# Gate and up tiles as two steps, with attention work placed by beats of eight matmuls

## The diff under test

The GU step is split into a `G` and a `U` step of eight matmuls each, on the same two banks as before. A generator `chunk(c)` yields after every eight matmuls (a beat; a `proj` of 16 has two beats, the second without matmuls of its own). Attention slots stand at every third beat, `x2T` steps at the beat after a slot's beat, and the `norm` step of a slot one beat after the slot. In the order of ScalarE the tanh belongs to `G`, in that of VectorE both products belong to `U`. The prologue keeps its order; the last chunk has no slots.

```diff
@@ class Attn @@
             if k < NU:
                 put("softmax", u, sb)
             if 0 <= k - 1 < NU:
-                put("norm", u - 1)
+                self.due = u - 1
+
+        def settle(self):
+            if self.due is not None:
+                put("norm", self.due)
+                self.due = None
@@ def gu(c, m) @@
-        put("GU", c, m, next_pair())
+        pb = next_pair()
+        put("G", c, m, pb)
+        yield
+        put("U", c, m, pb)
         nxt = c * HC + m + NWGU - 1
         if c * HC + m > 0 and nxt < NCK * HC:
             put("wgu", nxt)
+        yield
@@ the chunks @@
-    for c in range(NCK - 1):
-        att = Attn(c + 1, (5,))
-        pos, due = [0.0], [0.0]
-
-        def step(w):
-            pos[0] += w
-            while not att.done() and pos[0] > due[0]:
-                att.slot()
-                due[0] += 1.45
+    def chunk(c):
         for m in range(HC):
-            gu(c, m)
-            tick(2)
-            step(1.0)
+            yield from gu(c, m)
...
             if m in (17, 20):
-                t = 0 if m == 17 else 1
-                proj(c + 1, t)
-                tick(2)
-                step(1.0)
...
+                yield from project(c + 1, 0 if m == 17 else 1)
         for t in range(NTC):
-            for _ in down(c, t):
-                tick()
-                step(0.5)
-            if t == 0:
-                while not att.done():
-                    att.slot()
+            yield from down(c, t)
             if t < 2:
-                proj(c + 1, t + 2)
-                tick(2)
+                yield from project(c + 1, t + 2)
+
+    def project(c, t):
+        put("proj", c, t, next_pair())
+        yield
+        later(3, lambda: put("out1", c, t))
+        later(4, lambda: between.append(("x2T", c, t)))
+        if t < 2:
+            later(4, lambda: put("x0", c, t + 2))
+            later(9, lambda: put("bias", c, t + 2))
+        yield
+
+    between = []
+    for c in range(NCK - 1):
+        att = Attn(c + 1, (5,))
+        for beat, _ in enumerate(chunk(c)):
+            if beat % 3 == 0 and not att.done():
+                att.slot()
+            elif between and beat % 3 == 1:
+                put(*between.pop(0))
+            tick()
+            if beat % 3 == 1:
+                att.settle()
+        assert att.done()
         flush()
+        while between:
+            put(*between.pop(0))
@@ TensorE @@
-                    for a in range(2):
-                        claim(("GU", c, m), b + a)
-                        group(bank(b + a)[:, 0:CT], ...)
+                    claim(("GU", c, m), b + a)       # a = 0 for G, 1 for U
+                    group(bank(b + a)[:, 0:CT], ...)
```

More of the change, by code:

```diff
@@ L103, in __init__ @@
         def __init__(self, c, banks):
-            self.u0, self.banks, self.k = NU * c, banks, 0
+            self.u0, self.banks, self.k, self.due = NU * c, banks, 0, None
         def done(self):
@@ L207, in make_order @@
             if m in (17, 20):
-                t = 0 if m == 17 else 1
-                proj(c + 1, t)
-                tick(2)
-                step(1.0)
-                later(4, lambda c=c, t=t: put("x0", c + 1, t + 2))
-                later(9, lambda c=c, t=t: put("bias", c + 1, t + 2))
-        for t in range(NTC):
-            for _ in down(c, t):
-                tick()
-                step(0.5)
-            if t == 0:
-                while not att.done():
-                    att.slot()
-            if t < 2:
-                proj(c + 1, t + 2)
-                tick(2)
+                yield from project(c + 1, 0 if m == 17 else 1)
+        for t in range(NTC):
+            yield from down(c, t)
+            if t < 2:
+                yield from project(c + 1, t + 2)
[18 more added lines that the diff above has]
+            if beat % 3 == 1:
+                att.settle()
+        assert att.done()
         flush()
+        while between:
+            put(*between.pop(0))
     c = NCK - 1
     for m in range(HC):
-        gu(c, m)
-        tick(2)
+        for _ in gu(c, m):
+            tick()
     for t in range(NTC - 1):
@@ L248, in psum_of @@
         return (step[-1],)
-    if kind in ("S", "proj", "GU"):
+    if kind in ("S", "proj"):
         return (step[-1], step[-1] + 1)
+    if kind in ("G", "U"):
+        return (step[-1] + (kind == "U"),)
     if kind == "down":
@@ L273, in use_of @@
         return (kind, step[1])
-    if kind in ("Q", "proj", "x2T", "GU"):
+    if kind in ("Q", "proj", "x2T"):
         return (kind, step[1], step[2])
+    if kind in ("G", "U"):
+        return ("GU", step[1], step[2])
     return ("down", step[1], step[2])
@@ L303, in build_program @@
     place = places(order)
-    pair = {use_of(s): s[3] for s in order if s[0] in ("proj", "GU", "down")}
+    pair = {use_of(s): s[3] for s in order if s[0] in ("proj", "G", "down")}
     sbank = {s[1]: s[2] for s in order if s[0] == "S"}
@@ L548, in tensor_program @@
                     mm.then_inc(full[7], 1)
-                elif kind == "GU":
+                elif kind in ("G", "U"):
                     _, c, m, b = step
                     gm = c * HC + m
-                    if m == 0:
+                    a = 0 if kind == "G" else 1
+                    if m == 0 and a == 0:
                         t.wait_ge(free[7], got(("x2T", c, NTC - 1), 7))
-                    t.wait_ge(d_wgu[gm % NWGU], 16 * (gm // NWGU + 1))
+                    if a == 0:
+                        t.wait_ge(d_wgu[gm % NWGU], 16 * (gm // NWGU + 1))
                     x = xbuf((c + 1) % 2)
-                    for a in range(2):
-                        claim(("GU", c, m), b + a)
-                        group(bank(b + a)[:, 0:CT],
-                              [(wgu_sb[:, gm % NWGU, a, k, :], x[:, k, :])
-                               for k in range(DC)], full[b + a])
+                    claim(("GU", c, m), b + a)
+                    group(bank(b + a)[:, 0:CT],
+                          [(wgu_sb[:, gm % NWGU, a, k, :], x[:, k, :])
+                           for k in range(DC)], full[b + a])
                 elif kind == "down":
@@ L681, in vector_program @@
                     ).then_inc(free[7], 1)
-                elif kind == "GU":
+                elif kind == "U":
                     _, c, m, b = step
@@ L792, in scalar_program @@
                     square("LN2", step[1], step[2], down_rb(step[1], step[2]))
-                elif kind == "GU":
+                elif kind == "G":
                     _, c, m, b = step
```

## What the kernel has to compute

```python
q = x @ q_w.T                                  # 16 heads of 64
k, v = split(x @ kv_w.T)                       # one head of 64 each
attn = softmax(q_h @ k.T * 0.125) per window of 256
x = layernorm(x + concat_h(attn @ v) @ proj_w.T + proj_b)
h = silu(x @ wg.T) * (x @ wu.T)                # wg, wu: int8 / 127, (3072, 1024)
x = layernorm(x + h @ wd.T)                    # wd: int8 / 127, (1024, 3072)
```

## Where the time went without the edit

| | |
|---|---|
| median of 3 runs (lowest, highest) | 801.72 us (801.2, 889.12) |
| profiled execution: its own time, span of its slowest core | 796.66 us, 795.1 us |
| spans of the eight cores | 789.9 to 795.1 us |
| TensorE (PE) busy | 728.0 us, 92% of the span |
| VectorE (DVE), ScalarE (ACT), GpSimd (POOL) busy | 414.9, 253.2, 125.8 us |
| chain of waits that ended last: PE, DVE, ACT, issue | 70%, 14%, 7%, 6% |
| one softmax row maximum (L644, DVE) | 1,215 ns |
| one exponential (L774, ACT), its accumulator read | 472 ns, 203 ns |
| one multiplication of the division (L656, DVE), one copy out of bank 7 (L663) | 313 ns, 686 ns |
| granted TensorE clock by core | 0.976 to 0.984 |

### Its profile

One profiled execution on the slowest core, in us unless ns is written; L12 is line 12 of the kernel. 1 busy time (PEld: TensorE's weight loads), 2 busy tenths in 40 slices (PEclk: granted clock), 3 DMA queues, 4 the chain that ended last, 5 costly groups with the idle time before them and its releaser, 6 DMA issues.

```text
span 795.1 us, 12160 instructions; the slowest of 8 cores (789.9 to 795.1 us)
## 1 busy us (share of the span) xinstructions
PE 728.0 (92%) x4072; PEld 338.1 (43%) x4072; DVE 414.9 (52%) x821; ACT 253.2 (32%) x763; POOL 125.8 (16%) x205
## 2 busy tenths in 40 slices
PE   5985787999999899899998999899998999999996
PEld 3342343444444344344444444344443444444442
DVE  0568474477777332577777232677775233333222
ACT  1543342344454011344443111444542111111112
POOL 6004000111311201112212111113013002111000
PEclk8998899999999999999999999999999999999999
DMA  8999010333313301533332010733232003444011
GB/s 121 171 192 402 2 54 1 123 142 117 124 55 107 104 27 54 185 107 133 107 119 87 34 54 26 230 115 132 81 106 106 28 28 132 160 151 143 25 54 53
DMA packets 21514, 83.35 MB, mean 105 GB/s; under 512 B 2384, under 2 KB 2384, under 8 KB 20432
## 3 DMA queue, kind: packets, MB, share of 16 engines
q0 software_dynamic: 16704, 65.81, 27.8%
q1 hardware_dynamic: 4608, 16.52, 5.7%
q10 hardware_dynamic: 144, 0.26, 0.1%
HBM read 54.53 MB, written 8.39 MB: 79 GB/s over the span
## 4 chain that ended last, share of the span: by engine, by line
PE 70%; DVE 14%; ACT 7%; issue 6%; DMA 1%; DVEq 0%; POOL 0%; ACTq 0%; POOLq 0%
PE ps L421 35%; PE ps L577 20%; PE ps L535 6%; ACT eb L774 5%; DVE nm L644 4%; PE ps L503 3%; PE ps L487 2%; DVE at L663 2%; PE ps L518 2%; DVE tb L687 2%; DVE eb L656 2%; DMA xb<-xfc 1%; PE ps L588 1%; DVE x2s L616 1%; PE ps L448 1%
## 5 line engine op out<-in xcount | busy, mean ns | idle before, releaser
L421 PE MATMUL ps<-xb,wgu_sb 128*128 128x512 bf16 x1536 | 344.0, 382 | 0.0
L421 PEld LDWEIGHTS ps<-xb,wgu_sb 128*128 128x128 bf16 x1536 | 147.1, 98 | 182.0 <-issue 13.7
L577 PE MATMUL ps<-wdres,hbuf 128*128 128x512 bf16 x720 | 158.5, 379 | 0.0
L774 ACT ACTIVATE eb<-ps,nm 128x256 bf16<-128x256 f32 x256 | 117.8, 472 | 121.2 <-DVE nm L644 121.2
L687 DVE SCALAR_TENSOR_TENSOR tb<-tb,ps 128x512 f32<-128x512 f32 x96 | 65.9, 686 | 120.5 <-ACT tb L797 120.5
L577 PEld LDWEIGHTS ps<-wdres,hbuf 128*128 128x128 bf16 x720 | 69.9, 98 | 83.5 <-issue 0.6
L755 ACT ACTIVATE x2s<-rb,ln 128x1024 bf16<-128x1024 f32 x31 | 35.6, 1148 | 184.1 <-DVE ln L610 184.1
L865 POOL DMA_DIRECT2D wgu_sb<-wgu x96 | 54.0, 567 | 248.0 <-PE ps L421 248.0
L797 ACT ACTIVATE tb<-ps 128x512 f32<-128x512 f32 x96 | 56.7, 601 | 81.8 <-PE ps L421 81.8
L644 DVE TENSOR_REDUCE nm<-ps 128x4 f32<-128x1024 f32 x64 | 77.8, 1215 | 0.0
L692 DVE SCALAR_TENSOR_TENSOR hbuf<-tb,ps 128x512 bf16<-128x512 f32 x96 | 66.0, 688 | 18.4 <-PE ps L421 11.1
(11 more groups left out here) (76 smaller groups left out, 369.7 us busy)
## 6 DMA issues: line engine op xcount, KB each, us to landing
wgu_sb<-wgu POOLq DMA_DIRECT2D x96, 512.0 KB, 3.5
rb<-xtm SPq DMA_DIRECT2D x16, 512.0 KB, 7.1
y<-rb SPq DMA_DIRECT2D x15, 512.0 KB, 2.6
wdres<-wd POOLq DMA_DIRECT2D x3, 2048.0 KB, 62.1
hbuf<-wq POOLq DMA_DIRECT2D x8, 256.0 KB, 15.4
wpsb<-wp POOLq DMA_DIRECT2D x2, 1024.0 KB, 39.8
xb<-xfc POOLq DMA_DIRECT2D x2, 512.0 KB, 9.4
xb<-xfc POOLq DMA_DIRECT2D x1, 1024.0 KB, 25.3
```

The source lines that it names most:

```text
L421: last = t.matmul(out, lhs, rhs, start=i == 0, stop=i == len(pieces) - 1, tile_position=tpos)
L577: mm = t.matmul(bank(b + n)[:, 0:512], H_v[:, k, ti * 128:(ti + 1) * 128], wd_sb[:, k, n * 512:(n + 1) * 512], start=k == 0, stop=k == HC - 1)
L774: ex = s.activation(e_sb[:, u % NE, x, :], bank(b + h)[:, wt * 256:(wt + 1) * 256], AF.Exp, bias=nm_sb[:, u % 4, x:x + 1], accum_out=sums_ ...
```

## Measured

Change in run time: -3.9%.

| | before | after |
|---|---|---|
| median (lowest, highest), 5 runs each | 801.2 us (797.31, 889.12) | 769.07 us (766.4, 784.99) |
| ratio to before, with its 95% interval | | 0.9612 (0.9585 to 0.964), faster |
| span of the slowest core in the profiled execution | 795.1 us | 767.3 us |
| spans of the eight cores | 789.9 to 795.1 us | 757.1 to 767.3 us |
| first, second, third mixed chunk on that core | 170.6, 171.2, 172.7 us | 160.5, 161.8, 161.8 us |

The kernel became about 31 us faster (0.0388 of 800 us). Some executions, as those of 889.12 and 784.99 us, ran slower with the cores of one die at a lower clock, and every ratio and interval here leaves such executions out. The gain came from the three mixed chunks: 10.1 + 9.4 + 10.9 = 30.4 us by the two traces. The last chunk did not move.

The account below looks back on a forecast made before the run. TensorE was taken to bound the three mixed chunks, losing some 11 us each to waits at attention slots. With 2 to 3 us left, the gain was 3 x about 9 = 27 us: 801.7 - 27 = 775 us, range 768 to 788.

Parts of the forecast that it names:

- some 11 us of waits a chunk: TensorE in each mixed chunk: waits at attention slots plus slow matmuls, some 11 us in the third, nearly the same in others.
- Smaller waits: TensorE in the third mixed chunk: waits of 0.2 to 0.6 us on exponentials and division, about 3 us together.
- x2T next to a slot: Slot transposes directly after x2T wait 1.49 and 2.45 us for bank 7; eight or sixteen matmuls each side cover the copy.
- The clock behind a wait: Third chunk, behind the last bank 7 wait: a gate-and-up group takes 5.31 us instead of 3.62, another 1.7 us lost.
- the first two chunks lost nearly the same: First and second mixed chunks: TensorE loses nearly the same as the third chunk's some 11 us.
- Three beats are enough for scores to free their banks: Between slots, about 5.4 us fits the row maximum and exponentials, 1.2 + 1.9 us, plus up to 1.5 us of VectorE work.
- The two that were foreseen to stay: Second slot may wait about 1 us behind layer norm; the slot behind the first proj has only 16 matmuls to the next.
- The later division: The division of a slot has two beats before its transposes; no size given.
- 9 us a chunk: Gain expected in each of three mixed chunks, all on TensorE's path, with 2 to 3 us of waits left.
- The other side: Tanh behind four exponentials frees gate banks late: 0.5 us at 57 slots, 28 us, time 802; chances 0.12 within 2%, 0.02 slower.

## Looking back

### Why the prediction was right

**The cause.** The kernel became 31 us faster, 801.2 to 769.07 us, because TensorE stopped waiting at attention slots in the three chunks that mix FFN and attention. Two things did it. One is the place of x2T, the eight transposes of normed rows that go through the same PSUM bank 7 as the transposes of a slot: with only these moved away from a slot, and slots and division where they were, the kernel took 779.14 us against 800.41, a ratio of 0.9747. The other is the even spacing of the slots: with even slots but x2T back ahead of a slot the ratio was 0.9787. Together they gave 0.9612. The two parts overlap, so neither has a fixed share: the transposes' place is worth 20 us with uneven slots and 14 us with even ones, the spacing 17 us alone and 11 us on top. The interval of 0.9736 to 0.9837 around 0.9787 leaves room in these differences, but the chunks of the traces say the same, 19.3 against 14.1 us for the transposes. The split of the gate-and-up step is what makes the finer places possible, and shows no effect of its own: with x2T alone moved it was in the kernel, and in a chunk without slow matmuls all waits but those around x2T stayed as before.

**What bounds the chunks, and how much is waiting.** The prediction counted some 11 us of waits a chunk on TensorE from its timeline, clock loss included. The waits of the third chunk sum to 9.4 us, plus 1.7 us of slow matmuls: right for that chunk. Smaller waits, called about 3 us, are 9.4 - 2.26 - 1.49 - 2.45 = 3.2 us.

**x2T next to a slot.** The prediction said that waits of 1.49 and 2.45 us before a slot's transposes come from bank 7 being copied out and would vanish with 8 or 16 matmuls between. They did, on all mixed chunks. It named only the copy of 0.7 us; the trace shows that most of the longer wait was VectorE's queue, a division and two gate-and-up products taken before the copy.

**The clock behind a wait.** A group that took 5.31 us instead of 3.62 was counted as lost through the wait ahead of it, and as won back. The granted clock was 0.67 in that stretch, and 1.00 in each mixed chunk after the change. The low level went with the long waits: with x2T alone moved, none stood at its old place, and a group of 5.31 us stood behind the wait of 2.26 us at the chunk's second slot. That the first two chunks lost nearly the same was too much: on the slowest core the first had such a stretch, the second had none. The Trainium skill ("TensorE: Matmul & The Clock Gate", section "What's actually happening") says that this clock has two levels, 1.2 and 2.4 GHz, set by how busy TensorE has lately been. The trace agrees on the levels, with weight loads 0.43 us apart in the slow stretch, and matmul groups of 3.62 us for 16 outside it.

**Three beats are enough for scores to free their banks.** Right: the waits on the exponentials fell from 4.0 to 1.2 us in the third chunk. The two that were foreseen to stay did: about 1 us at a chunk's second slot (measured 0.87 and 0.88 in the second and third chunk) and one behind the first `proj` (0.35 us). A third one, of 0.28 us on the division, was not foreseen.

**The later division.** The prediction gave it two beats of room and no price. With even slots it has none: with the division at once the ratio was 0.9597 against 0.9612. With uneven slots it harms. With x2T moved it took the kernel from a ratio of 0.9747 to 0.9949, by a wait of 2.85 us in each chunk and slow matmuls behind it; with the slots and transposes of before, the split and the later division made the kernel 0.7% slower (interval 0.3% to 1.1%).

**The terms that were off.** The prediction took 11 us a chunk as lost, left 2 to 3 us of waits and so took 9 us a chunk as the gain. The chunks fell by 10.1, 9.4 and 10.9 us, and 775 us was 6 us too high. Three sizes were off, and two of them cancel. Waits and slow matmuls of the slowest core came to 9.2, 9.4 and 11.1 us, so 11 was too much for two chunks. The waits left were 0.4, 1.5 and 1.5 us, less than allowed: I had expected small waits at the slots between the second one and the first `proj`, and there are none. These two alone would give some 26 us, near the 27 of the sum. The remaining 4 us are short gaps that the listed waits leave out, up to 0.16 us around each of them and others too short to be listed; the prediction did not count them, and 38 listed waits in the three chunks became 7. That the sum came as near as it did is partly luck.

**The other side.** It was feared that four exponentials ahead of a tanh free the gate banks late and cost 0.5 us a slot. No wait of TensorE in a mixed chunk after the change is put down to the tanh or to the gate-and-up products on the slowest core; two other cores show one of 0.2 us, on a product.

**What stays open.** Why the same wait is followed by slow matmuls on one core and not on another was not settled. The move of x2T changes waits and clock at once, and no run splits its 20 us. The traces of the slowest cores give an estimate: before, two of the three chunks had a slow stretch of 1.7 us behind x2T, 3.4 us together, and the other 16 of the 19.3 us are the waits around x2T, 4.6 us a chunk as listed and a little more from start to start.

### What to carry to other kernels

When two kinds of work pass through the same PSUM bank, put matmuls that do not need it between them, and look at the in-order queue of the engine that empties the bank: the wait is the length of that queue and not of the copy. A wait of 2 us on a TensorE that is otherwise busy may cost nearly twice its length, since the matmuls behind it can run at half the clock (2.1 us of wait had 1.7 us of this behind it); so the longest waits are worth removing first. Such a stretch costs nothing where TensorE would next have waited for another engine. To share out a gain between two parts of a change, undo each of them alone: here each part was worth more when it came first. An experiment that undoes half of a change must also undo what was only safe because of the other half: here the later division, harmless with even slots, hid 16 of 20 us when the slots were put back.

### What the runs showed of the hardware

The clock fell only behind the longer waits, and not behind each. In the mixed chunks of the kernel before, over its eight cores, 40 waits lasted 2.25 us or more, and behind 17 of them a stretch of slow matmuls began within some 3 us (behind 15 of the 24 of 2.45 us, and 2 of the 16 of 2.26 us); behind the 24 waits of 1.5 to 1.6 us none did. With even slots and x2T ahead of a slot, it was 17 of 24 waits of 2.1 us, and none of the 24 of 1.3 to 1.6 us. With x2T alone moved, 10 of the 16 waits of 2.26 us had such a stretch, where the same waits had it twice in 16 before. With the slots and x2T of before and the later division, it was all 16 of these waits, 21 of the 24 of 2.86 us, 11 of the 24 of 1.9 to 2.0 us, and none of the 24 of 1.3 us. So the length of a wait alone does not decide it: the same wait of 2.26 us was followed by slow matmuls in 2, 10 or 16 of 16 cases. After the change the longest wait in the mixed chunks is 0.9 us on every core, and there is no slow stretch in them.

What a stretch costs depends on where it falls. Behind the 2.45 us wait it made the second mixed chunk of the kernel before 172.8 us long on two cores, against 171.0 to 171.2 on the six without one, 1.7 us. At a chunk's second slot, with x2T alone moved, it cost nothing: the third chunk took 165.7 to 165.8 us on the six cores that had it and 165.7 on the two that had not.
